# Attention row maxima: one reduction over four banks, and three bfloat16 pieces through TensorE

**Profiler page.** How to read it: one execution, slowest core, us unless ns; L and a number is a source line. 1 busy time by engine, 2 the same in 40 slices (tenths; PEclk the granted TensorE clock), 3 DMA queues, 4 the chain that set the end, 5 groups by cost and what they waited for, 6 DMA issues and landing times.

```text
span 60.8 us, 2766 instructions; the slowest of 8 cores (58.8 to 60.8 us)
## 1 busy us (share of the span) xinstructions
PE 54.3 (89%) x1183; PEld 38.8 (64%) x1183; DVE 42.3 (70%) x127; ACT 32.5 (53%) x78; POOL 21.5 (35%) x47
## 2 busy tenths in 40 slices
PE   2989999999998999987999999999979999979800
PEld 0317443685777677765678766877848897869500
DVE  1519923398968599996799994999582997634430
ACT  2704321689499966299824499626981153250300
POOL 4884796000004999951930005000005003271000
PEclk9999999999999999999999999999999999999999
DMA  0873896000000000000000000000000000002222
GB/s 0 121 238 98 249 274 218 15 0 0 11 0 0 11 0 11 5 0 0 16 0 11 0 0 11 0 0 11 0 0 11 0 0 0 0 11 84 89 94 79
DMA packets 2317, 2.53 MB, mean 42 GB/s; under 512 B 257, under 2 KB 2050, under 8 KB 2306
## 3 DMA queue, kind: packets, MB, share of 16 engines
q1 hardware_dynamic: 2162, 2.23, 11.7%
q10 hardware_dynamic: 144, 0.13, 1.9%
HBM read 1.84 MB, written 0.52 MB: 39 GB/s over the span
## 4 chain that ended last, share of the span: by engine, by line
PE 57%; DVE 19%; ACT 9%; DMA 6%; issue 4%; DVEq 0%
DVE s_top L550 8%; PE ps_s L762 8%; DMA w_qk<-w_qk_dram 6%; PE ps_s L691 4%; PE ps_s L781 4%; PE ps_y L726 4%; PE ps_s L887 3%; ACT wT L414 3%; PE ps_o L818 3%; PE ps_s L792 3%; PE ps_s L922 3%; DVE rden L567 3%; DVE km L534 3%; PE ps_z L714 2%; ACT qm L389 2%
## 5 line engine op out<-in xcount | busy, mean ns | idle before, releaser
L550 DVE TENSOR_REDUCE s_top<-ps_s 128x8 f32<-128x512 f32 x16 | 9.9, 684 | 3.3 <-PE ps_s L762 3.3
L291 POOL TENSOR_TENSOR rstd<-var_eps,minus_half 128x2 f32<-128x2 f32 x4 | 2.8, 700 | 20.2 <-DVE var_eps L509 20.2
L414 ACT ACTIVATE wT<-ps_s 128x1024 f32<-128x1024 f32 x8 | 7.7, 1016 | 4.0 <-PE ps_s L792 4.0
L389 ACT ACTIVATE qm<-qT,head_mask 128x256 f32<-128x256 f32 x16 | 6.8, 496 | 0.0
L276 POOL TENSOR_TENSOR rstd<-var_eps,minus_half 128x2 f32<-128x2 f32 x4 | 2.9, 717 | 10.1 <-DVE var_eps L509 10.1
L818 PEld LDWEIGHTS ps_o<-wT,vb 128*32 128x32 f32 x256 | 4.8, 110 | 1.4
L567 DVE RECIPROCAL rden<-ps_o 128x256 f32<-128x256 f32 x3 | 5.2, 1744 | 0.0
L534 DVE TENSOR_SCALAR km<-kT,head_mask 128x256 f32<-128x256 f32 x16 | 5.1, 380 | 0.1
L281 POOL TENSOR_SCALAR xn<-xt,mean_var,rstd 128x128 f32<-128x128 f32 x6 | 4.9, 827 | 0.4 <-POOL rstd L276 0.2
L818 PE MATMUL ps_o<-wT,vb 128*32 128x64 f32 x256 | 5.0, 219 | 0.0
L762 PE MATMUL ps_s<-km,qT 32*64 32x256 f32 x128 | 4.5, 386 | 0.4 <-ACT wT L414 0.2
(11 more groups left out here) (141 smaller groups left out, 109.2 us busy)
## 6 DMA issues: line engine op xcount, KB each, us to landing
xt<-x_dram SPq DMA_DIRECT2D x4, 128.0 KB, 4.8
cT<-ctxT_dram SPq DMA_DIRECT2D x4, 128.0 KB, 5.5
out_dram<-res SPq DMA_DIRECT2D x4, 128.0 KB, 2.1
a_in<-a_dram SPq DMA_DIRECT2D x1, 256.0 KB, 4.7
bwT<-bwT_dram SPq DMA_DIRECT2D x1, 256.0 KB, 6.5
w_rest<-w_rest_dram SPq DMA_DIRECT2D x1, 132.5 KB, 5.7
w_qk<-w_qk_dram ACTq DMA_DIRECT2D x1, 129.0 KB, 3.7
rows<-rows_dram SPq DMA_DIRECT2D x1, 0.5 KB
```

The lines of the kernel that those rows point to most:

```text
L389: nc.scalar.activation(qm[:, :, j2, a, :], qT[p % 2][:].rearrange("p (b q) -> p b q", b=PART_B), ACT.Copy, scale=head_mask[:, j:j + 1]).th ...
L414: nc.scalar.activation(wT[p % 2][:, :, a, :], ps_s[:].rearrange("p (g a q) -> p g a q", a=GROUP_PAIRS, q=PART_TOK)[:, :, a, :], ACT.Exp, s ...
L550: nc.vector.tensor_reduce(s_top[p % 2][:, :, g, 0:GROUP_HEADS], s_bank(g).rearrange("p (t j k) -> p t j k", t=PART_TILES, k=SEQ), AX_X, AL ...
```

**Starting point.**

- median of 3 runs: 62.2 us (61.63 to 62.24)
- the profiled execution: 62.65 us, span of its slowest core 60.8 us
- PE busy: 54.3 us, 89% of the span
- VectorE (DVE) busy: 42.3 us, 70%
- ScalarE (ACT) busy: 32.5 us, 53%
- chain that ended last: PE 57%, DVE 19%, ACT 9%, DMA 6%
- the reduction in that chain: DVE s_top 8%

**Reference program.**

```python
# x, ctx: (128, 64, 128) float32; 16 heads of 8
x = x + tanh(g_xattn) * xattn(layernorm(x), ctx)
x = x + tanh(g_ffn) * ffn(layernorm(x))          # two of 8 experts, gated by the first token
# xattn: q, k, v by projections with bias, then
scores = einsum('bhqd,bhkd->bhqk', q, k) / sqrt(8)
# |i - j| <= 64 holds for all 64 positions, so the window masks nothing
attn = softmax(scores)
out = einsum('bhqk,bhkd->bhqd', attn, v) @ Wo + bo
```

**Patch.** The four reductions of a part, one for each bank, become one over all four banks, into float32. Four more VectorE instructions, each waiting for the one ahead of it, split the maxima into three bfloat16 numbers whose sum is the float32 maximum: round, subtract, round, subtract. The pieces stand in three times four columns of the 32 of a group, so the product that turns them has the same shape as before, with bfloat16 operands and a bfloat16 identity; `spread` has minus one in the rows of all three pieces, so the product that takes the maxima off adds them up in PSUM. The copy of the turned maxima is stored as bfloat16. Two small VectorE instructions are added to the masks at the start.

```diff
-        spread = sb("spread", [P, GROUP_HEADS, SEQ])
+        ident_b = sb("ident_b", [P, P], BF16)
+        piece_rows = sb("piece_rows", [P, GROUP_HEADS])
+        spread = sb("spread", [P, GROUP_HEADS, SEQ], BF16)
...
-        s_top = each(sb, "s_top", 2, [P, PART_TILES, GROUPS, GROUP_ROWS])
-        topT = each(sb, "topT", 2, [P, PART_TOK])
+        s_top = each(sb, "s_top", 2, [P, GROUPS, PART_TILES, GROUP_HEADS])
+        s_rest = sb("s_rest", [P, GROUPS, PART_TILES, GROUP_HEADS])
+        s_pieces = each(sb, "s_pieces", 2, [P, PART_TILES, GROUPS, GROUP_ROWS], BF16)
+        topT = each(sb, "topT", 2, [P, PART_TOK], BF16)
...
+                nc.vector.tensor_reduce(piece_rows[:], row_of_32[:, 0:PIECES * GROUP_HEADS].rearrange("p (c j) -> p j c", c=PIECES), AX_X, ALU.add).then_inc(masks_ready, 1)
+                dve.wait_ge(masks_ready, 3)
+                nc.vector.tensor_scalar(spread[:], piece_rows[:].rearrange("p (j o) -> p j o", o=1).to_broadcast([P, GROUP_HEADS, SEQ]),
                                         -1.0, None, ALU.mult).then_inc(masks_ready, 1)
+                nc.vector.tensor_copy(ident_b[:], ident[:]).then_inc(masks_ready, 1)
...
             def row_max(p):
                 dve.wait_ge(s_filled, p + 1)
+                nc.vector.tensor_reduce(s_top[p % 2][:], ps_s[:].rearrange("p (g t j k) -> p (g t j) k", g=GROUPS, t=PART_TILES, k=SEQ),
+                                        AX_X, ALU.max).then_inc(s_max, 1)
+
+            def split_max(p):
+                def piece(c):
+                    return s_pieces[p % 2][:, :, :, GROUP_HEADS * c:GROUP_HEADS * c + GROUP_HEADS].rearrange("p t g j -> p g t j")
                 dve.wait_ge(top_cleared, min(p + 1, 2))
                 if p >= 2:
                     dve.wait_ge(topT_filled, p - 1)
-                for g in range(GROUPS):
-                    nc.vector.tensor_reduce(s_top[p % 2][:, :, g, 0:GROUP_HEADS], s_bank(g).rearrange("p (t j k) -> p t j k", t=PART_TILES, k=SEQ),
-                                            AX_X, ALU.max).then_inc(s_max, 1)
+                dve.wait_ge(s_max, p + 1)
+                nc.vector.tensor_copy(piece(0), s_top[p % 2][:]).then_inc(s_split, 1)
+                dve.wait_ge(s_split, 4 * p + 1)
+                nc.vector.tensor_tensor(s_rest[:], s_top[p % 2][:], piece(0), ALU.subtract).then_inc(s_split, 1)
+                dve.wait_ge(s_split, 4 * p + 2)
+                nc.vector.tensor_copy(piece(1), s_rest[:]).then_inc(s_split, 1)
+                dve.wait_ge(s_split, 4 * p + 3)
+                nc.vector.tensor_tensor(piece(2), s_rest[:], piece(1), ALU.subtract).then_inc(s_split, 1)
...
             row_max(0)
+            split_max(0)
...
                 row_max(p)
+                split_max(p)
...
             def maxima_T(p):
-                pe.wait_ge(s_max, GROUPS * (p + 1))
+                pe.wait_ge(s_split, 4 * (p + 1))
...
-                    last = nc.tensor.transpose(ps_z[:, P * t:P * t + P], s_top[p % 2][:, t, :, :].rearrange("p g r -> p (g r)"), ident[:])
+                    last = mm(ps_z[:, P * t:P * t + P], s_pieces[p % 2][:, t, :, :].rearrange("p g r -> p (g r)"), ident_b[:], start=True, stop=True)
```

More of the change, by code:

```diff
@@ L28 @@
 GROUPS, GROUP_ROWS = 4, 32
+PIECES = 3
 GROUP_HEADS = HEADS // GROUPS
@@ L200, in block_attention_experts @@
         v_filled, v_taken = sem("v_filled"), sem("v_taken")
-        s_filled, s_max = sem("s_filled"), sem("s_max")
+        s_filled, s_max, s_split = sem("s_filled"), sem("s_max"), sem("s_split")
         topT_filled, topT_taken = sem("topT_filled"), sem("topT_taken")
@@ L268, in clear_top @@
             def clear_top(n):
-                pool.memset(s_top[n][:], 0.0).then_inc(top_cleared, 1)
+                pool.memset(s_pieces[n][:], 0.0).then_inc(top_cleared, 1)
             def clear_vb(n):
@@ L489, in masks @@
                 dve.wait_ge(masks_ready, 2)
-                nc.vector.tensor_scalar(spread[:], row_of_32[:, 0:GROUP_HEADS].rearrange("p (j o) -> p j o", o=1).to_broadcast([P, GROUP_HEADS, SEQ]),
+                nc.vector.tensor_reduce(piece_rows[:], row_of_32[:, 0:PIECES * GROUP_HEADS].rearrange("p (c j) -> p j c", c=PIECES), AX_X, ALU.add).then_inc(masks_ready, 1)
+                dve.wait_ge(masks_ready, 3)
+                nc.vector.tensor_scalar(spread[:], piece_rows[:].rearrange("p (j o) -> p j o", o=1).to_broadcast([P, GROUP_HEADS, SEQ]),
                                         -1.0, None, ALU.mult).then_inc(masks_ready, 1)
+                nc.vector.tensor_copy(ident_b[:], ident[:]).then_inc(masks_ready, 1)
             def expert_mask():
@@ L627, in own_gates @@
                 if n == 0:
-                    dve.wait_ge(masks_ready, 4)
+                    dve.wait_ge(masks_ready, 6)
                 nc.vector.scalar_tensor_tensor(gmix[n][:], route[n][:, 16:16 + CB].rearrange("p (b o) -> p b o", o=1).to_broadcast([P, CB, 16]),
@@ L767, in maxima_T @@
             def maxima_T(p):
-                pe.wait_ge(s_max, GROUPS * (p + 1))
+                pe.wait_ge(s_split, 4 * (p + 1))
+                if p == 0:
+                    pe.wait_ge(masks_ready, 5)
                 pe.wait_ge(q_taken, p + 1)
                 for t in range(PART_TILES):
-                    last = nc.tensor.transpose(ps_z[:, P * t:P * t + P], s_top[p % 2][:, t, :, :].rearrange("p g r -> p (g r)"), ident[:])
+                    last = mm(ps_z[:, P * t:P * t + P], s_pieces[p % 2][:, t, :, :].rearrange("p g r -> p (g r)"), ident_b[:], start=True, stop=True)
                 last.then_inc(topT_filled, 1)
@@ L786, in less_maxima @@
                 if p == 0:
-                    pe.wait_ge(masks_ready, 3)
+                    pe.wait_ge(masks_ready, 5)
                 for a in range(GROUP_PAIRS):
```

**Estimate beforehand.** TensorE was busy 89%, but VectorE was taken as equally close to the limit around the change, its net +0.63 us a part outweighing TensorE's savings. Parts of +0.33, +0.63, +0.5, +0.33 summed to +1.8 us: 64.0 us, range 62.8 to 65.0.

**Effect.** Run time went up by 2.8%.

The changed kernel takes 63.97 us (63.4 to 64.36, four runs) against 62.22 us (61.63 to 62.81, four runs) for the kernel before: a ratio of 1.028, 95% interval 1.016 to 1.041. It is slower by about 1.8 us. Of every kernel some executions run over 1.5% slower than its fastest; the medians here are of all executions, the ratios leave the slow ones out.

A forecast was written before the change was run, and what follows sets the result against it.

The forecast's parts named there:

- TensorE's gain: On TensorE, taking off the maxima falls from 0.89 to 0.3 us, turning from 0.35 to 0.15: 0.8 us a part saved.
- The price of the split: On VectorE in each part, four small dependent instructions at 0.17 us and 0.03 of gap: some 0.83 us.
- The one reduction: On VectorE, one reduction of 2048 columns takes about 2.28 us against 2.48 for the four: 0.2 us gained.
- part 2: Third of the four parts: VectorE's net +0.63 us less the slack, so +0.5 us.
- Part 1: Second of the four parts: +0.63 us, all on VectorE.
- Part 0: First of the four parts: VectorE reaches the set-up products, and the means ScalarE awaits, 0.33 us later.
- Part 3: Last part: VectorE normalises the heads 0.63 us later, TensorE had 0.3 us of other work there: +0.33 us.
- The other side: Split instructions under 0.1 us each; TensorE's 0.8 us a part counts in parts 2, 3: 61.2 us; faster: chance 0.07.

**Why the prediction was right, and where its terms were off.**

The prediction said 64.0 us, 1.8 us slower, because VectorE, which is last or nearly last in every part, gets more to do than it is spared, while TensorE's gain falls where TensorE does not decide. The kernel took 63.97 us. The mechanism is the one that was predicted; that the total came out within 0.1 us is partly luck, since the parts missed by up to 0.5 us and the misses cancel.

**The main cause is the split.** Four VectorE instructions of 32 columns, each waiting for the one ahead, stand between the row maxima and everything that VectorE and TensorE do behind them in a part. With the split left out and the bfloat16 products kept (one reduction that writes a rounded maximum, the same for all keys of a row, so that it drops out of the softmax quotient) the kernel ran at 0.976 of the time before, against 1.028 with it. With the split and TensorE left in float32 it ran at 1.041. In parts 2 and 3, each taken from the start of one reduction over the scores to the next (part 3: to the gates), the split cost 0.8 to 1.0 us, whether TensorE worked in float32 or in bfloat16.

**The price of the split: right in kind, too low by 0.15 us.** The prediction took 0.17 us and 0.03 us of gap from a 4-column instruction, 0.83 us for the four. The four measured 0.18 and 0.19 us, with 0.22 us from start to start, and the first began 0.13 us behind the reduction (0.10 in parts 0 and 1, where there is one wait fewer). With the split VectorE's reciprocal starts 3.19 us behind the start of the reduction, with the split alone left out 2.21: together 0.98 us. Of this 0.10 us is not the four instructions: the change also moved two waits for other engines from ahead of the reduction to between it and the split. In the kernel with split and float32, which leaves them ahead, the first small instruction began 0.03 us behind the reduction and the reciprocal 3.09 us behind its start, so the four alone cost 0.88 us against the predicted 0.83. Against the kernel before (2.41) the reciprocal came 0.78 us later and not 0.63. The Trainium skill, in "VectorE: DVE Perf Modes", section "The TRN2 errata — SBUF-src ops pay a fixed extra latency per instruction", gives (N+151)/0.96 ns for a float32 tensor_tensor; for N = 32 this is an estimate of 191 ns, and the trace agrees with 0.19 us. By the same formula 33 ns of these are columns. The runs say the same: 4 columns took 0.17 us and 32 columns 0.18 to 0.19, so nearly all of the cost comes with the instruction and not with its columns.

**The one reduction: as said.** 2.28 us was predicted and 2.29 measured, against 2.48 for four. Alone it made the kernel 1% faster (0.990 of the time before).

**TensorE's gain: as said in size, and mostly not on the path.** 0.8 us a part was predicted. In part 2, turning the maxima had kept the key scores back by 32.15 - 31.78 = 0.37 us and now does by 32.49 - 32.27 = 0.22; from the key scores to the query projection, with the taking off between, it was 34.16 - 32.15 = 2.01 us and is 33.85 - 32.49 = 1.36. Together that is 0.80 us. Over the four parts this is 3.2 us of TensorE time, and the swap from float32 to bfloat16 bought 0.7 us of it with the split in place: the kernel with split and float32 takes 35.23 us over the four parts, the changed one 34.53.

**The sum came out by terms that missed both ways.** Predicted +0.33, +0.63, +0.5, +0.33 us for parts 0 to 3; measured +0.61, +0.11, +0.50, +0.52. Parts 0 and 3 missed by +0.28 and +0.19, part 1 by -0.52: that these cancel was not foreseen.

- Part 1 was the largest miss, and the step that failed is the assumption that the rest of VectorE's order stays as long as it was. Before the change one of its four masked keys took 0.82 us and not 0.35, beside a GpSimd instruction that added two tiles in SBUF from 25.27 to 26.09 us. In the changed kernel GpSimd's instruction starts 4.14 us behind part 1's reduction (24.19 - 20.05) and not 4.80 (25.27 - 20.47), and has ended before the masked keys begin: 1.66 us became 1.13. With that GpSimd instruction and the one behind it moved away in the kernel before, and nothing else, the masked keys took 1.14 us on all cores. So on VectorE's way through part 1 the reciprocal came 0.80 us later (3.21 us behind the reduction, before 2.41), the masked keys took 0.53 us less, and they began 0.14 us sooner behind the product ahead of them (0.35 us for 0.49; why is open): +0.13 us, and +0.11 was measured. A kernel before without that wait would not have been 0.5 us faster, though: with the GpSimd instructions moved its part 1 took 8.54 us in place of 8.77, so that against it the change costs 0.34 us in part 1. The Trainium skill, in "SBUF — State Buffer", section "Who interferes with whom", says that a tensor_scalar in a two-port mode and a GpSimd instruction hold the pair of ports they share for a whole instruction, one blocking the other. The trace fits this: the masked key beside the GpSimd instruction took 0.47 us longer and ended 0.15 us behind it (26.24 and 26.09), and GpSimd's instruction took 0.82 us where it took 0.72 apart from them. That this masked key ran in such a mode no run here shows.
- Part 0: the set-up products start 3.16 us behind the reduction (13.94 - 10.78) and not 2.71 (14.57 - 11.86), +0.45 where +0.33 was predicted, by the dearer split and a wait behind the reduction. The rest is on TensorE: the query scores that end part 0 took 1.25 to 1.40 us in place of 1.12, behind an idle time of 0.64 to 0.78 us. The split does not do this, as they took 1.18 to 1.40 us with bfloat16 and no split too. The scores that end part 1 also took 1.38 us in the float32 kernel with GpSimd's instructions moved, without such an idle time, at a granted clock of 1.00 in both; why is open.
- Part 3: VectorE's reciprocal came 0.79 us later (4.20 us behind the reduction, before 3.41), where 0.63 had been taken; less the 0.3 us of other work that TensorE had there, as the prediction said, 0.5 us is left.

**The other side** was that instructions this short cost under 0.1 us each, with 61.2 us. They cost 0.22 from start to start, and the kernel in which they cost nothing, since they were not there, took 60.52 us, 0.7 us under this rival's own figure: without the split VectorE's earlier hand-over and TensorE's gain add up to 1.3 us over the four parts, 1.0 of it by bfloat16.

**What to carry to other kernels.**

Price a change that trades matrix passes for vector instructions by the number of dependent vector instructions, not by their elements: here 32 columns cost 0.22 us from start to start, four in a row outweighed 0.8 us less work for TensorE a part, and dropping them turned a loss of 2.8% into a gain of 2.4%. Put waits that are long fulfilled ahead of a long instruction and not between it and the one that needs its result: here two of them cost 0.10 us a part (0.07 where one of the two is absent). Before splitting a number to keep it exact, ask whether it has to be exact: what is subtracted before a softmax cancels, so a rounded maximum served. And when every stage should shift by the same amount, look for the stage that shifts less: here it held two engines in each other's way.

**What the runs showed of the hardware that was not expected.**

- Removing a wait of 0.5 us on VectorE (the GpSimd instruction beside the masked keys) changed nothing that could be measured in the total (ratio 0.999 to 1.008): the next scores began 0.44 us sooner but took 0.22 us longer, and the part shortened by 0.23 us.
- A copy of 32 columns met GpSimd too. In the kernel with split and float32, the first copy of part 1 took 0.40 or 0.41 us in place of 0.18 on the seven cores where a GpSimd memset was still running when it began, and ended within 0.04 us of it; on the eighth core, where the memset had ended, it took 0.18. Core 5:

```profile
20.76 0.95 POOL L274 MEMSET vb<- 128x1024 f32 x1
21.34 0.40 DVE L559 CAST s_pieces<-s_top 128x32 bf16<-128x32 f32 x1
```

- The same 16 float32 products of the query scores took from 1.12 to 1.40 us at one granted clock. It came behind a long idle time of TensorE in part 0 and without one in part 1, and no run here isolates it.
